# Dealing the rows of a mixture of experts to tiles of two sizes

**Profiler page.** The page is one execution under the profiler, slowest core; times in us unless marked ns, Lnnn a source line. Parts: engine busy times, 40 slices in busy tenths (PEclk is TensorE's granted clock), DMA queues, the critical chain, the costliest instruction groups (busy, mean ns, idle before and its releaser), DMA issues. The chain is left out here.

```text
span 1545.3 us, 27281 instructions
## 1 busy us (share of the span) xinstructions
PE 1278.4 (83%) x7480; PEld 1027.0 (66%) x7480; DVE 1081.3 (70%) x3072; ACT 778.7 (50%) x1163; POOL 936.0 (61%) x746
## 2 busy tenths in 40 slices
PE   3565659888719999999997389999639999999994
PEld 1333437666618888888886156666528888888884
DVE  4999958787736666666674359997636666766662
ACT  4656447666404444444442389999224444444441
POOL 3666416888743766666666207777635666666665
PEclk9888869999959999999999689999559999999997
DMA  4000001121245666666663202222156666666663
GB/s 151 1 0 0 1 7 48 60 62 55 74 147 137 146 146 146 145 145 145 146 146 47 60 14 78 83 70 63 63 173 137 144 145 148 145 146 146 146 127 34
DMA packets 135226, 149.76 MB, mean 97 GB/s; under 512 B 25714, under 2 KB 98418, under 8 KB 135156
## 3 DMA queue, kind: packets, MB, share of 16 engines
q1 hardware_dynamic: 81604, 110.00, 24.1%
q0 software_dynamic: 53120, 37.79, 17.4%
q10 hardware_dynamic: 432, 1.15, 0.2%
HBM read 97.87 MB, written 51.00 MB: 96 GB/s over the span
## 5 line engine op out<-in xcount | busy, mean ns | idle before, releaser
L1060 ACT ACTIVATE experts_gelu<-bank,experts_b_bg 128x512 f32<-128x512 f32 x312 | 214.6, 688 | 416.5 <-PE bank L1008 413.9
L986 POOL DMA_INDIRECT residual_rows<-experts_y_tm,experts_places x156 | 249.0, 1596 | 154.6 <-DVE experts_y_tm L1102 78.1
L986 POOL DMA_INDIRECT out<-experts_y_tm,experts_places x156 | 248.4, 1592 | 155.1 <-DVE experts_y_tm L1102 82.8
L1031 PEld LDWEIGHTS bank<-experts_w_down,experts_hidden 128*128 128x128 f32 x2496 | 290.4, 192 | 9.8 <-issue 2.7
L1031 PE MATMUL bank<-experts_w_down,experts_hidden 128*128 128x128 f32 x2496 | 291.3, 275 | 1.9 <-issue 1.9
L1089 DVE SCALAR_TENSOR_TENSOR experts_hidden<-bank,experts_b_bg,experts_gelu 128x512 f32<-128x512 f32 x312 | 227.1, 748 | 53.3 <-ACT experts_gelu L1060 48.5
L1006 PE MATMUL bank<-experts_x_high,experts_w_up_high 128*128 128x512 f32 x624 | 261.0, 418 | 0.0
L1008 PE MATMUL bank<-experts_x_high,experts_w_up_low 128*128 128x512 f32 x624 | 248.2, 398 | 0.0
L1007 PE MATMUL bank<-experts_x_low,experts_w_up_high 128*128 128x512 f32 x624 | 247.8, 397 | 0.0
L692 POOL DMA_INDIRECT expert_rows_in<-cmix_r_normed,cmix_slot_lists x128 | 130.0, 1015 | 37.7 <-issue 37.1
L692 POOL DMA_INDIRECT expert_rows_in<-attn_r_normed,attn_slot_lists x128 | 125.3, 979 | 44.8 <-issue 39.2
(11 more groups left out here) (277 smaller groups left out, 2346.1 us busy)
## 6 DMA issues: line engine op xcount, KB each, us to landing
experts_w_up<-in_moe_up SPq DMA_DIRECT2D x78, 512.0 KB, 4.2
experts_w_down<-in_moe_down SPq DMA_DIRECT2D x78, 320.0 KB, 3.0
experts_x_tm<-expert_rows_in SPq DMA_DIRECT2D x78, 264.0 KB, 3.9
expert_rows_in<-filler_rows SPq DMA_DIRECT2D x18, 264.0 KB, 2.5
residual<-in_x SPq DMA_DIRECT2D x16, 256.0 KB, 2.9
residual_rows<-residual SPq DMA_DIRECT2D x16, 256.0 KB, 2.3
residual<-residual_rows SPq DMA_DIRECT2D x16, 256.0 KB, 3.1
out<-residual SPq DMA_DIRECT2D x16, 256.0 KB, 2.4
```

What stands on the lines that cost most here:

```text
L986: pool.indirect_dma_start(res, bass.IndirectOffsetOnAxis(ap=ids[b][:, j:j + 1], axis=0), yt[b][:, j, :], None, compute_op=ALU.add).then_in ...
L1031: last = pe.matmul(psY[b][:, j * P:(j + 1) * P], hd[b][:, c, j * P:(j + 1) * P], wd[b][:, c * P:(c + 1) * P], start=c == 0, stop=c == HID - 1)
L1060: act.activation(gl[c % 2][:], psG[c % 2][:], ACT.Gelu, bias=bu[b][:, HID + c:HID + c + 1]).then_inc(gelu_done, 1)
```

**Old kernel.**

| | kernel before |
|---|---|
| profiled execution, its own time | 1547.07 us |
| its span in the trace | 1545.3 us |
| mean granted TensorE clock | 0.922 |
| PE busy | 1278.4 us (83%) |
| DVE busy | 1081.3 us (70%) |
| ACT busy | 778.7 us (50%) |
| POOL busy | 936.0 us (61%) |
| moved by DMA | 149.76 MB, mean 97 GB/s |

**Computes.**

```python
x = x + attn_a(layernorm(x))       # time mix and channel mix
x = x + ffn(layernorm(x))          # experts, first time
x = x + attn_b(layernorm(x))       # linear attention
x = x + ffn(layernorm(x))          # experts, second time, same weights

def ffn(x):                        # 8192 tokens of 128, E = 8 experts, top 2, hidden 512
    probs = softmax(x @ router_w.T)
    gates = top-2 probabilities, zero elsewhere
    for each expert e:
        y = gelu(x @ wg_w[e].T + wg_b[e]) * (x @ w1_w[e].T + w1_b[e])
        out += (y @ w2_w[e].T + w2_b[e]) * gates[e]
```

**Modification.** The plan now deals each expert's rows first to tiles of 512 rows, 24 in all, as far as the counts fill them, and what is left to 23 tiles of 256 rows, which follow. All tiles still load the whole weights of their expert. A tile of 256 rows has two blocks of 128 in place of four, so its moving operands, activations and vector operations are half as wide, and it does half as many transposes, last products and stores. Rows that are computed in an expert stage, with those that are only filling, go from 39 x 512 = 19,968 to 24 x 512 + 23 x 256 = 18,176. The order of the parts of a step on each engine is the same. The loop of two tiles is now two loops, one for each size, with unrolled steps between them.

```diff
 
-XTILES = 2 * TILES * P // ROWS + E - 1
+
+
+BIG = 24
+HALVES = (2 * TILES * P - BIG * ROWS) // (ROWS // 2) + E - 1
+XTILES = BIG + HALVES
 LN_EPS = 1e-5
 K_CLAMP = 60.0
 SCALE = float(HD) ** -0.5
...
+
+    return T4 if t < BIG else T4 // 2
+
+
+def landed(t):
+
+
+    return sum(tile_blocks(k) * 16 for k in range(t % 2, t + 1, 2))
+
+
+def two_sizes(eng, *parts):
...
+
+    lag_max = max(lag for lag, _ in parts)
+    head = (lag_max + 3) // 2 * 2
+    mid = BIG + (lag_max + 1) // 2 * 2
+    end = XTILES // 2 * 2
+
+    def step(s):
+        for lag, part in parts:
+            if 0 <= s - lag < XTILES:
+                part(s - lag, (s - lag) % 2, (s - lag) // 2, tile_blocks(s - lag))
+
+    def steps(first, last, blocks):
+        with eng.Fori(first // 2, last // 2) as h:
+            for u in range(2):
+                for lag, part in parts:
+                    k = u - lag
+                    part(h * 2 + k, k % 2, h + k // 2, blocks)
+
+    for s in range(head):
+        step(s)
+    steps(head, BIG, T4)
+    for s in range(BIG, mid):
+        step(s)
+    steps(mid, end, T4 // 2)
+    for s in range(end, XTILES + lag_max):
+        step(s)
 
...
         link(dve.tensor_copy(m.tail_row[:], m.carry[0:1, :]))
         link(dve.tensor_tensor(cnt, m.carry[:], base, ALU.subtract))
-        link(dve.tensor_tensor(self.cmp16[:], cnt.unsqueeze(2).to_broadcast([P, E, 16]),
-                               m.const[:, C_TILE0:C_TILE0 + 16].unsqueeze(1).to_broadcast([P, E, 16]), ALU.is_gt))
-        link(dve.tensor_reduce(nt8, self.cmp16[:], AX, ALU.add))
-        link(dve.tensor_tensor_scan(inc8, m.ones[:, 0:E], nt8, 0.0, ALU.mult, ALU.add))
-        link(dve.tensor_tensor(exc8, inc8, nt8, ALU.subtract))
-
-        link(dve.scalar_tensor_tensor(rb, exc8, -float(ROWS), base, ALU.mult, ALU.add))
-        jj = m.const[:, C_J:C_J + XTILES].unsqueeze(2).to_broadcast([P, XTILES, E])
-
-        def by_tile(x):
-            return x.unsqueeze(1).to_broadcast([P, XTILES, E])
+        link(dve.scalar_tensor_tensor(self.cmp16[:], by_step(cnt), 1.0 - ROWS, steps, ALU.add, ALU.is_gt))
+        link(dve.tensor_reduce(full, self.cmp16[:], AX, ALU.add))
+        link(dve.tensor_tensor_scan(inc_f, m.ones[:, 0:E], full, 0.0, ALU.mult, ALU.add))
+        link(dve.tensor_tensor(exc_f, inc_f, full, ALU.subtract))
+        dve.tensor_scalar(last_b, inc_f, float(BIG), None, ALU.min)
+        link(dve.tensor_scalar(first_b, exc_f, float(BIG), None, ALU.min))
+        dve.scalar_tensor_tensor(row_b, first_b, -float(ROWS), base, ALU.mult, ALU.add)
+        link(dve.tensor_tensor(big, last_b, first_b, ALU.subtract))
+        dve.scalar_tensor_tensor(past_b, big, float(ROWS), base, ALU.mult, ALU.add)
+        link(dve.scalar_tensor_tensor(rest, big, -float(ROWS), cnt, ALU.mult, ALU.add))
+        link(dve.scalar_tensor_tensor(self.cmp16[:], by_step(rest), 2.0, steps, ALU.mult, ALU.is_gt))
+        link(dve.tensor_reduce(halves, self.cmp16[:], AX, ALU.add))
+        link(dve.tensor_tensor_scan(inc_h, m.ones[:, 0:E], halves, 0.0, ALU.mult, ALU.add))
+        link(dve.tensor_tensor(exc_h, inc_h, halves, ALU.subtract))
+        link(dve.scalar_tensor_tensor(row_h, exc_h, -float(ROWS // 2), past_b, ALU.mult, ALU.add))
 
         after, begun, own, roff, sel = (self.tile_w[:, k] for k in range(5))
-        dve.tensor_tensor(after, jj, by_tile(inc8), ALU.is_ge)
-        dve.tensor_scalar(trow[:, 0, :], m.const[:, C_J:C_J + XTILES], float(ROWS), -float(DUMMY), ALU.mult, ALU.add)
-        link(dve.tensor_tensor(begun, jj, by_tile(exc8), ALU.is_ge))
+        for part, tiles_of, inc, exc, row in ((slice(0, BIG), BIG, last_b, first_b, row_b), (slice(BIG, XTILES), HALVES, inc_h, exc_h, row_h)):
+            jj = m.const[:, C_J + part.start:C_J + part.stop].unsqueeze(2).to_broadcast([P, tiles_of, E])
+            at = m.const[:, C_ROW + part.start:C_ROW + part.stop].unsqueeze(2).to_broadcast([P, tiles_of, E])
+
+            def by_tile(x):
+                return x.unsqueeze(1).to_broadcast([P, tiles_of, E])
+
+            dve.tensor_tensor(after[:, part], jj, by_tile(inc), ALU.is_ge)
+            dve.tensor_tensor(begun[:, part], jj, by_tile(exc), ALU.is_ge)
+            last = dve.tensor_tensor(roff[:, part], at, by_tile(row), ALU.add)
+        link(last)
         link(dve.tensor_tensor(own, begun, after, ALU.subtract))
-        link(dve.tensor_tensor(roff, trow[:, 0, :].unsqueeze(2).to_broadcast([P, XTILES, E]), by_tile(rb), ALU.add))
         link(dve.tensor_tensor(sel, own, roff, ALU.mult))
-        dve.tensor_reduce(trow[:, 1, :], sel, AX, ALU.add)
-        link(dve.tensor_reduce(trow[:, 2, :], after, AX, ALU.add))
-        dve.tensor_scalar(m.tile_first[:], trow[:, 2, :], float(E - 1), -8.0, ALU.min, ALU.add)
+        dve.tensor_reduce(trow[:, 0, :], sel, AX, ALU.add)
+        link(dve.tensor_reduce(trow[:, 1, :], after, AX, ALU.add))
+        dve.tensor_scalar(m.tile_first[:], trow[:, 1, :], float(E - 1), -8.0, ALU.min, ALU.add)
 
         dve.memset(self.change[:, 0, 0:1], 0.0)
-        link(dve.tensor_tensor(self.change[:, 0, 1:], trow[0:1, 2, 1:], trow[0:1, 2, 0:XTILES - 1], ALU.not_equal))
-        link(dve.scalar_tensor_tensor(self.change[:, 0, :], trow[0:1, 2, :], float(E), self.change[:, 0, :], ALU.is_ge, ALU.max))
-        link(dve.scalar_tensor_tensor(self.change[:, 1, :], self.change[:, 0, :], float(T4 * 16),
-                                      m.const[0:1, C_LANDED:C_LANDED + XTILES], ALU.mult, ALU.add))
-        dve.tensor_scalar(m.tile_landed[:], self.change[:, 1, :], float(T4 * 16), None, ALU.max)
-        dve.tensor_scalar(m.tile_row[:], trow[0:1, 1, :], float(DUMMY), None, ALU.add)
-        dve.tensor_scalar(m.tile_expert[:], trow[0:1, 2, :], float(E - 1), None, ALU.min).then_inc(self.rows_ready, 1)
+        link(dve.tensor_tensor(self.change[:, 0, 1:], trow[0:1, 1, 1:], trow[0:1, 1, 0:XTILES - 1], ALU.not_equal))
+        link(dve.scalar_tensor_tensor(self.change[:, 0, :], trow[0:1, 1, :], float(E), self.change[:, 0, :], ALU.is_ge, ALU.max))
+        link(dve.tensor_tensor(self.change[:, 1, :], self.change[:, 0, :], m.const[0:1, C_STEP:C_STEP + XTILES], ALU.mult))
+        link(dve.tensor_tensor(self.change[:, 0, :], self.change[:, 1, :], m.const[0:1, C_LANDED:C_LANDED + XTILES], ALU.add))
+        dve.tensor_scalar(m.tile_landed[:], self.change[:, 0, :], float(T4 * 16), None, ALU.max)
+        dve.tensor_scalar(m.tile_row[:], trow[0:1, 0, :], float(DUMMY), None, ALU.add)
+        dve.tensor_scalar(m.tile_expert[:], trow[0:1, 1, :], float(E - 1), None, ALU.min).then_inc(self.rows_ready, 1)
...
-                sp.dma_start(xt[b][:], xs[bass.ds(r, ROWS), :].rearrange("(p r) d -> p r d", p=P)).then_inc(x_in[b], 16)
-
...
-            pipelined(sp, XTILES, (0, load_w), (0, load_x), (1, load_biases), (1, load_down))
+            two_sizes(sp, (0, load_w), (0, load_x), (1, load_biases), (1, load_down))
 
...
-                for j in range(T4):
+                for j in range(n):
...
+            two_sizes(pool, (3, store))
...
-                for j in range(T4):
+                for j in range(n):
...
-                        x = (xh[b][:], xl[b][:])
+                        x = (xh[b][:, 0:n * P], xl[b][:, 0:n * P])
...
-                        product(psG[c % 2][:], (wh[b][:, wg], wl[b][:, wg]), x).then_inc(gate_done, 1)
-                        product(psU[c % 2][:], (wh[b][:, w1], wl[b][:, w1]), x).then_inc(up_done, 1)
+                        product(psG[c % 2][:, 0:n * P], (wh[b][:, wg], wl[b][:, wg]), x).then_inc(gate_done, 1)
+                        product(psU[c % 2][:, 0:n * P], (wh[b][:, w1], wl[b][:, w1]), x).then_inc(up_done, 1)
...
-                for j in range(T4):
+                for j in range(n):
...
-            pipelined(pe, XTILES, (1, transpose), (2, up((0, 1))), (3, down), (2, up((2, 3))))
+            two_sizes(pe, (1, transpose), (2, up((0, 1))), (3, down), (2, up((2, 3))))
...
-                        act.activation(gl[c % 2][:], psG[c % 2][:], ACT.Gelu, bias=bu[b][:, HID + c:HID + c + 1]).then_inc(gelu_done, 1)
+                        act.activation(gl[c % 2][:, 0:n * P], psG[c % 2][:, 0:n * P], ACT.Gelu, bias=bu[b][:, HID + c:HID + c + 1]).then_inc(gelu_done, 1)
...
-            pipelined(act, XTILES, (1, w_high), (1, x_high), (2, gelu((0, 1))), (2, gelu((2, 3))))
+            two_sizes(act, (1, w_high), (1, x_high), (2, gelu((0, 1))), (2, gelu((2, 3))))
...
+                dve.tensor_copy(mt[b][:, 0:n, :], xt[b][:, 0:n, P:])
+                dve.tensor_tensor(xl[b][:, 0:n * P], psT[:, 0:n * P], xh[b][:, 0:n * P], ALU.subtract).then_inc(xl_ready, 1)
...
-                        dve.scalar_tensor_tensor(hd[b][:, c, :], psU[c % 2][:], bu[b][:, c:c + 1], gl[c % 2][:],
+                        dve.scalar_tensor_tensor(hd[b][:, c, 0:n * P], psU[c % 2][:, 0:n * P], bu[b][:, c:c + 1], gl[c % 2][:, 0:n * P],
...
-            def bias(i, b, h):
+            def bias(i, b, h, n):
```

(113 more changed lines are left out.)

**After the run.** The edit saved 0.9% of the run time.

The changed kernel takes 1533.76 us, the median of 4 runs (1530.65 to 1535.12), against 1547.8 us before (4 runs). The ratio is 0.991, with a 95% interval of 0.9897 to 0.9922: faster by 14 us, 0.9%, with no overlap between the runs of the two. The profiled executions have spans of 1545.3 us before and 1531.8 us after, 13.5 us apart.

A forecast was written before the change was run, and what follows sets the result against it. A loop of waits was to bound small tiles at 6.5 us: 23 x 6.5 - 144 = +5.5 us a stage, drain -4.3, plan +2, so +3.2 a stage, +6.4 in all, 1554 us, range 1518 to 1580.

The forecast's parts named there:

- TensorE gives up the pace: In small tiles TensorE alone would need 4.8 us, so a loop of waits was expected to set the pace instead.
- the rival of the forecast: Loads stay off the path and VectorE's 5.3 us paces small tiles, giving 1498 us; chance of any faster result 0.33.
- the other rival: In small tiles a granted clock sinking with TensorE's gaps makes the kernel slower than forecast; no size or chance given.
- The vector operations: In small tiles an operation of 0.69 or 0.75 us keeps a fixed part and falls to about 0.43 us.
- The loop through the last weights: In small tiles bias, last-weights load, GELU, hidden operations and split take 6.5 us a tile, +5.5 us a stage.
- Changes of expert: Where the expert changes, two stores and a 2.55 us wait make 6.3 us, no more than the 6.5 us loop.
- The drain: At each expert stage's end, half of the last tile's four stores and vector work goes, about -4.3 us a stage.
- The longer plan: The longer plan of tiles was to add 2 us to each expert stage.

**Why the prediction was wrong.**

**The forecast.** It said 1554 us, slower by 6.4 us; the kernel became faster by 14 us, to 1533.8 us, inside the range that was given, but on the other side. The step that failed is the length of the loop of waits in a small tile, 6.5 us in the sum: the trace has 6.0, and the mean step was 6.1, where 6.3 would break even. The loop itself was named rightly.

**TensorE gives up the pace: right.** Tiles of 512 rows take 9.61 us and fill TensorE. Tiles of 256 rows would need 4.8 us of TensorE and by the forecast 5.3 us of VectorE; they take 6.1 us, with TensorE 86% and VectorE 76% busy. That is about 5.2 us of TensorE a tile, more than forecast, and 4.6 us of VectorE, less, so VectorE's work did not set the pace, as the rival of the forecast had it. Nor did the clock sink with TensorE's gaps, the other rival: it was granted at 1.00, its 2.4 GHz level, in both stretches of small tiles that were read, 730 to 830 and 1420 to 1505 us. The vector operations shrank as forecast: the bias went from 0.69 to 0.42 us for half the elements, so about 0.15 us of it does not shrink. The Trainium skill, "VectorE: DVE Perf Modes", section "The TRN2 errata", has a measured fixed term of about 150 cycles in an operation of VectorE, which at the 0.96 GHz of its table is 0.16 us by estimate; the trace agrees with it, with 0.15.

**The loop through the last weights: right in kind, mis-sized.** The last weights of a tile are asked for after a bias, and the GELU of that tile waits for them, then hidden operations, split and the next bias follow. The forecast added 6.5 us; the trace has 6.00: bias 0.42, to the issue 0.17, to GELU's start 2.98, to the hidden operations 0.50, these 0.80, the split 1.13. The trace has no room for the 0.3 us that was added for semaphores: each part of the loop begins within 0.1 us of the end of the one before, or before it, and the 0.17 and 2.98 us hold theirs already. The hidden operations and the split overlap their successors by 0.1 us each. At 6.1 us of mean step in place of 6.5, over 2 x 23 tiles, that is 17 to 18 us, and this one term turns the sign. Giving the last weights a semaphore of their own took the wait away and let the step fall to 5.8 us where the expert stays. Of this gain in the loops the long step told of below took back 6.2 us; about 4 us more came from the ends of the loops, where the sum took full steps: the last two of a stage are about 5.1 and 4.3 us.

**Changes of expert: the mechanism was named and its landing mis-sized.** The forecast took the 2.55 us wait that stands at the end of the kernel before, and called the 6.3 us that it makes with two stores no further cost. Among small tiles GpSimd's idle time before such a store is mostly 4.3 to 5.5 us, 4.6 where the expert changes every other tile for a while, and since VectorE has to wait for the same landing, four stores and one wait make 12 us for two tiles, a second loop as long as the first. Either one alone holds the step at 6.1 us or a little more: without the waits for landed stores it was 6.13 to 6.26 us, with a semaphore of its own for the last weights alone 6.15 us at changes, and with both edits 5.74. The loops of the two stages changed by +3.4 and -3.7 us with the one and the other edit alone, and by -13.2 us with both; the whole kernel by -7, -3 and -20 us, as the first edit also shortens the ends of the stages. That the forecast's 6.3 us comes near the 6.0 us of this loop is luck: its wait was too short by 2 us, and the wait is paid once for two tiles and not for each.

**The passage from large to small: missed.** In the first stage the last large tile changes expert, so its four stores, 7.1 us, begin only once those of the tile before have landed, 5.2 us after the last of these was issued. VectorE has to wait for their landing two tiles later, when the steps are already short; one step takes 12.3 us, a loss of 6.2. In the second stage the last large tile has the expert of the one before, and no step is long. With 20 large tiles, where that holds in the first stage too, the long step was gone. So its cause is the change of expert on the last large tile, not the loop code between the sizes.

**The drain: right, and more than forecast.** The forecast had -4.3 us a stage. From the last bias on, the first stage's end took 6.0 us less and the second's 3.4. The last tiles hold no rows, and each waits for the stores of the one before; they have two stores now in place of four. With the waits for landed stores taken from the small tiles the end of the second stage fell by another 5.2 us.

**The longer plan: wrong, 0 in place of +2.** The plan on VectorE did grow, from 6.5 to 9.2 us ahead of the first stage and from 6.5 to 8.9 ahead of the second, but it is off the path: from the last count of the routing to the first GELU of the experts the trace has 28.7 and 30.5 us before, 27.8 and 29.2 after.

**The main cause of the outcome.** In each stage 15 large tiles of 9.61 us, 144 us, give way to 23 small ones of 6.1 us, 140 us, since a small tile loads and splits whole weights and waits for whole round trips of DMA. TensorE had 41 us less to do (1237.3 in place of 1278.4), and most of that came back as its idle time, 14% of the stretches of small tiles, about 39 us. The loops gained 4.1 us net, with one long step of 6.2 us taken off, and the ends of the stages 9.4 us. Turning four more large tiles into eight small ones in each stage took the kernel back to 1551.7 us, no faster than it was at first.

**What to carry to other kernels.**

Smaller tiles pay only if their step shrinks as their rows do, so work out the break-even step first (here 9.61 x 15 / 23 = 6.3 us) and compare it with each loop of waits that does not shrink: load, first use, and the operation that frees the buffer. Add such a loop from start to start out of one timeline, and add nothing for semaphores on top: 0.4 us in a step of 6 decided the sign here. Where two loops are nearly as long, taking one away shows little, so a test has to take away each alone and both.

**What the runs showed of the hardware.**

A wait for landed indirect stores depends on what the DMA engines carry beside them. GpSimd's idle time before a store that waits for the landing of the one before, at the end of the changed kernel, where no loads are under way, in the trace of its last stores:

```profile
1523.92 1.55 POOL L1049 DMA_INDIRECT out<-experts_y_tm,experts_places  x1 [2.45 <-DMA out<-experts_y_tm,experts_places]
```

That is 2.45 us, against 4.60 us once amid the loads of small tiles (DMA share 0.77). But loads alone do not make it long. In the kernel before, amid the loads of large tiles (DMA share 0.69), it was mostly 2.5 to 2.9 us, and for two tiles among the small ones of the changed kernel it was 2.58 and 2.67 us. The load of the first weights, 512 KB, the last store before the wait and the store after it, in the case of 4.60 us and in that of 2.58 us:

```profile
755.20 0.33 SPq L1017 DMA_DIRECT2D experts_w_up<-in_moe_up  x1
...
755.37 1.56 POOL L1049 DMA_INDIRECT residual_rows<-experts_y_tm,experts_places  x1 [0.30 <-issue]
...
761.53 1.55 POOL L1049 DMA_INDIRECT residual_rows<-experts_y_tm,experts_places  x1 [4.60 <-DVE experts_y_tm L1166]
...
1423.87 0.34 SPq L1017 DMA_DIRECT2D experts_w_up<-in_moe_up  x1
...
1425.93 1.55 POOL L1049 DMA_INDIRECT out<-experts_y_tm,experts_places  x1 [0.30 <-issue]
...
1430.06 1.55 POOL L1049 DMA_INDIRECT out<-experts_y_tm,experts_places  x1 [2.58 <-DVE experts_y_tm L1166]
```

The load was asked for 0.17 us before the last store in the first case and 2.1 us before it in the second. The waits at changes of expert, tiles 23 to 37 of both stages, follow the same pattern: where the load was asked for at most 0.2 us before the last store or up to 1.4 us after it, the idle time was 4.3 to 5.5 us (11 waits), where 1.8 us before it 3.4 us (2), and where 2.1 or 2.4 us before it 2.6 and 2.7 us. That this load makes the difference is an inference from these times and was not tried. The load of the last weights, 320 KB, did not slow down in the same way, 2.98 us from issue to GELU's start in the step shown against 2.9 us from issue to landing before. The Trainium skill, "DMA: Bandwidth & Descriptors", section "Latency and other measured facts", ties the fixed cost of a DMA to the load on HBM: "Lighter HBM load → smaller fixed cost". The stores agree with that in these two cases, 2.45 us without loads and 4.60 us amid them; the load of the last weights does not show it.
